# Attention with two of eight groups summed from the exps, and other work moved between its groups

### What is the reference?

```python
# x: (8, 2048, 1024)
q = (x @ Wq.T).reshape(b, t, 8, 256)
kv_latent = x @ Wkv_down.T                      # 64 wide
k = (kv_latent @ Wk_up.T).reshape(b, t, 8, 256)
v = (kv_latent @ Wv_up.T).reshape(b, t, 8, 256)
attn = softmax(einsum('bqhd,bkhd->bhqk', q, k) / 16, axis=-1)
out = einsum('bhqk,bkhd->bqhd', attn, v).reshape(b, t, 2048) @ Wo.T
...
h = silu(einsum('bsd,hd->bsh', x, wg)) * einsum('bsd,hd->bsh', x, wu)
return einsum('bsh,dh->bsd', h, wd)             # hidden width 3072
...
x = x + attention(layernorm(x))
x = x + ffn(layernorm(x))
```

### What does the change do?

Per unit from the second on, groups 2 and 3 get no sum of two exps on VectorE; TensorE multiplies both exps of such a group by ones, four matmuls in place of two. The exp buffers of these groups are released by TensorE. Queries, projections, residuals, mean, mean of squares, variance and rstd stand at other groups.

```diff
@@ -149,6 +149,13 @@
     def hid_at(c, tb):
         o = (c % NHALF) * T + tb * 512
         return hid[:, o:o + 512]
+
+    def added(n):
+
+        return n < 8 or n % 8 not in (2, 3)
+
+    def sums_to(n):
+        return sum(added(i) for i in range(n + 1))
 
     with nc.Block() as block:
 
@@ -363,12 +370,18 @@
 
             def weights(n):
 
-                e.wait_ge(v_pr, n + 1)
                 if n >= 8 and n % 8 == 0:
                     e.wait_ge(v_den, n // 8)
-                for hd in (0, 1):
-                    m = e.matmul(UD[hd * 64:hd * 64 + 64, :], ones, PR[n % NR][:, hd * 512:(hd + 1) * 512],
-                                 start=(n % 8 == 0), stop=(n % 8 == 7))
+                if added(n):
+                    e.wait_ge(v_pr, sums_to(n))
+                    tiles = [PR[n % NR]]
+                else:
+                    e.wait_ge(a_exp, 2 * n + 2)
+                    tiles = [PT[2 * n % NP], PT[(2 * n + 1) % NP]]
+                for P in tiles:
+                    for hd in (0, 1):
+                        m = e.matmul(UD[hd * 64:hd * 64 + 64, :], ones, P[:, hd * 512:(hd + 1) * 512],
+                                     start=(n % 8 == 0), stop=(n % 8 == 7))
                 m.then_inc(p_den, 1)
 
             def project(tb, o, M, lo=0, hi=NPAIR):
@@ -460,37 +473,41 @@
                 w = tb * NCH
                 for g in range(8):
                     attend(u, g)
-                    if g in (0, 1) and u + 1 < NU:
+                    if g in (0, 1, 3) and u + 1 < NU:
                         if p == 0:
                             e.wait_ge(v_msb, NPAIR)
+                            e.wait_ge(v_var, NTB + tb)
                         else:
-                            e.wait_ge(v_wo, w + 3 * p - 1)
-                        queries(u + 1, M0, (0, 2)[g], (2, 8)[g])
-                    if p == 0 and g in (4, 5):
-                        e.wait_ge(v_var, NTB + tb)
-                        project(tb, 0, M1, 2 * g - 8, 2 * g - 6)
-                    if p == 0 and g in (6, 7):
+                            e.wait_ge(v_wo, w + (0, 2, 4, 7)[p])
+                        queries(u + 1, M0, {0: 0, 1: 2, 3: 6}[g], {0: 2, 1: 6, 3: 8}[g])
+                    if p == 0 and g == 6:
+                        project(tb, 0, M1)
+                    if p == 0 and g == 7:
                         e.wait_ge(v_qp, u + 2)
-                        project(tb, 1, M0, 2 * g - 12, 2 * g - 10)
+                        project(tb, 1, M0)
                     if p in (1, 2):
                         o = 3 * p - 1
-                        if g == 3:
-                            e.wait_ge(v_wo, w + o)
-                            project(tb, o, M1)
-                        if g in (4, 5):
+                        if g == 4:
+                            e.wait_ge(v_wo, w + o - 1)
+                            project(tb, o, M1, 0, 3)
+                        if g == 5:
+                            project(tb, o, M1, 3, 4)
                             e.wait_ge(v_qp, u + 2)
-                            project(tb, o + 1, M0, 2 * g - 8, 2 * g - 6)
-                        if g in (6, 7):
+                            project(tb, o + 1, M0, 0, 2)
+                        if g == 6:
+                            project(tb, o + 1, M0, 2, 4)
+                        if g == 7:
                             e.wait_ge(v_wo, w + o + 1)
-                            project(tb, o + 2, M1, 2 * g - 12, 2 * g - 10)
-                    if p == 3 and g in (3, 4):
+                            project(tb, o + 2, M1)
+                    if p == 3 and g in (4, 5):
                         e.wait_ge(v_wo, w + NCH)
                         e.wait_ge(g_xb, w + NCH)
-                        mean(NTB + tb, M1, 4 * g - 12, 4 * g - 8)
-                    if p == 3 and g in (5, 6):
-                        e.wait_ge(v_mean, tb + 1)
+                        mean(NTB + tb, M1, 4 * g - 16, 4 * g - 12)
+                    if p == 3 and g in (6, 7):
+                        if u + 1 < NU:
+                            e.wait_ge(v_qp, u + 2)
                         e.wait_ge(g_sq, w + NCH)
-                        mean_sq(NTB + tb, M1, SQ2, 4 * g - 20, 4 * g - 16)
+                        mean_sq(NTB + tb, M0, SQ2, 4 * g - 24, 4 * g - 20)
 
             def gate_up(n):
                 c, tb = FFN_UNITS[n]
@@ -580,7 +597,11 @@
                 e.wait_ge(p_s, s + 1)
                 if s >= NP:
                     e.wait_ge(p_pv, s - NP + 1)
-                    e.wait_ge(v_pr, (s - NP) // 2 + 1)
+                    n = (s - NP) // 2
+                    if added(n):
+                        e.wait_ge(v_pr, sums_to(n))
+                    else:
+                        e.wait_ge(p_den, n + 1)
                 e.activation(PT[s % NP], PS[s % 2], AF.Exp, scale=SC_ATTN).then_inc(a_exp, 1)
 
             square(0)
@@ -597,9 +618,10 @@
                     rstd(tb + 1)
             for s in range(NKC, NSTEP):
                 u, kc = s // NKC, s % NKC
-                if u >= NPAIR and u % NPAIR == NPAIR - 1 and kc == 15:
-                    rstd(NTB + u // NPAIR - 1)
+                if u >= 2 * NPAIR and u % NPAIR == 0 and kc == 6:
+                    rstd(NTB + u // NPAIR - 2)
                 expo(s)
+            rstd(2 * NTB - 2)
 
             def silu(n):
                 e.wait_ge(p_gate, n + 1)
@@ -779,7 +801,12 @@
             for u in range(1, NU):
                 tb, p = u // NPAIR - 1, u % NPAIR
                 for g in range(8):
-                    pair_sum(u * 8 + g - 1)
+                    if g == 0 and p == 0 and tb > 0:
+                        second_var(tb - 1, M0)
+                    if g == 0 and p == 1 and tb >= 0:
+                        residual(tb, 1, M0)
+                    if added(u * 8 + g - 1):
+                        pair_sum(u * 8 + g - 1)
                     if g == 0:
                         sums(u - 1)
                     if g == 2:
@@ -799,29 +826,29 @@
                         if p == 3 and g in (6, 7):
                             fold_o(g - 4)
                     else:
-                        if g == 2 and u + 1 < NU:
+                        if g == 4 and u + 1 < NU:
                             queries(u + 1, M0)
                         if p == 0:
                             if g == 5 and tb > 0:
                                 second_centre(tb - 1)
-                            if g == 6:
-                                residual(tb, 0, M1)
                             if g == 7:
                                 if tb > 0:
                                     second_norm(tb - 1)
-                                residual(tb, 1, M0)
+                                residual(tb, 0, M1)
                         if p in (1, 2):
                             o = 3 * p - 1
-                            if g == 4:
+                            if p == 2 and g == 0:
+                                residual(tb, 4, M1)
+                            if g == 6:
                                 residual(tb, o, M1)
-                            if g == 6:
+                            if g == 7:
                                 residual(tb, o + 1, M0)
-                            if g == 7:
-                                residual(tb, o + 2, M1)
-                        if p == 3 and g == 5:
+                        if p == 3 and g == 0:
+                            residual(tb, 7, M1)
+                        if p == 3 and g == 6:
                             second_mean(tb, M1)
-                        if p == 3 and g == 7:
-                            second_var(tb, M1)
+
+            second_var(NTB - 2, M0)
             pair_sum(NSTEP // 2 - 1)
 
             def hidden(n):
```

### What did one profiled run look like?

How to read it: one execution, slowest core, us unless ns; L and a number is a source line. 1 busy time by engine, 2 the same in 40 slices (tenths; PEclk the granted TensorE clock), 3 DMA queues, 4 the chain that set the end, 5 groups by cost and what they waited for, 6 DMA issues and landing times.

```text
span 883.6 us, 14041 instructions; the slowest of 8 cores (879.9 to 883.6 us)
## 1 busy us (share of the span) xinstructions
PE 813.4 (92%) x4600; PEld 344.9 (39%) x4600; DVE 377.0 (43%) x480; ACT 327.8 (37%) x388; POOL 102.1 (12%) x152
## 2 busy tenths in 40 slices
PE   7788887887987788899999999999999999999998
PEld 3333332332332233344444444444444444444443
DVE  2475765885776677575121121222221211212222
ACT  1467887876787688523111111000011111110000
POOL 7000001220140033002100000000200000000000
PEclk9799999998899899999999999999999999999999
DMA  8999921000000002107712122000382212001223
GB/s 125 162 173 204 250 70 57 2 1 1 1 2 1 1 1 25 26 1 111 126 27 48 27 47 47 1 1 1 45 135 36 47 25 48 1 1 48 96 95 143
DMA packets 25762, 49.91 MB, mean 56 GB/s; under 512 B 1760, under 2 KB 5856, under 8 KB 25696
## 3 DMA queue, kind: packets, MB, share of 16 engines
q0 software_dynamic: 17264, 32.25, 23.5%
q1 hardware_dynamic: 8432, 16.78, 5.7%
HBM read 72.88 MB, written 8.39 MB: 92 GB/s over the span
## 4 chain that ended last, share of the span: by engine, by line
PE 73%; ACT 8%; issue 8%; DVE 8%; DMA 2%; POOL 0%; ACTq 0%; DVEq 0%; POOLq 0%
PE pm L554 19%; PE ps L508 13%; PE ps L513 13%; ACT att L584 8%; PE pu L508 6%; PE pu L513 6%; PE ps L344 4%; PE pu L359 3%; PE pm L380 3%; PE pm L331 2%; DMA xr<-wq 2%; DVE hid L743 2%; PE pu L370 1%; DVE pr L721 1%; PE pm L247 1%
## 5 line engine op out<-in xcount | busy, mean ns | idle before, releaser
L584 ACT ACTIVATE att<-ps 128x1024 bf16<-128x1024 f32 x256 | 245.1, 1025 | 83.7 <-PE ps L344 68.4
L554 PE MATMUL pm<-hid,att 128*128 128x512 bf16 x768 | 166.1, 379 | 2.4 <-DVE hid L833 2.4
L610 ACT ACTIVATE kva<-ps 128x512 bf16<-128x512 f32 x64 | 38.1, 597 | 249.0 <-PE ps L508 249.0
L344 PE MATMUL ps<-att,kva 64*128 64x512 bf16 x512 | 94.0, 395 | 31.7 <-ACT att L584 26.9
L833 DVE SCALAR_TENSOR_TENSOR hid<-ps,kva 128x512 bf16<-128x512 f32 x64 | 44.1, 691 | 159.4 <-PE ps L513 159.4
L554 PEld LDWEIGHTS pm<-hid,att 128*128 128x128 bf16 x768 | 75.0, 98 | 93.4 <-issue 3.3
L865 DVE TENSOR_TENSOR xr<-pm,xr 128x512 f32<-128x512 f32 x64 | 44.2, 691 | 124.2 <-PE pm L554 124.2
L359 PE MATMUL pu<-att,kvt 128*64 128x512 bf16 x512 | 79.2, 400 | 2.3 <-ACT att L584 2.2
L721 DVE TENSOR_TENSOR pr<-att 128x1024 bf16<-128x1024 bf16 x85 | 61.7, 729 | 35.9 <-ACT att L584 35.5
L344 PEld LDWEIGHTS ps<-att,kva 64*128 64x128 bf16 x512 | 25.6, 94 | 106.9 <-issue 106.2
L508 PE MATMUL ps<-xh,wgu 128*128 128x512 bf16 x256 | 61.7, 385 | 0.0
(11 more groups left out here) (99 smaller groups left out, 713.4 us busy)
## 6 DMA issues: line engine op xcount, KB each, us to landing
xr<-x SPq DMA_DIRECT2D x4, 2048.0 KB, 18.1
out<-xr SPq DMA_DIRECT2D x7, 1024.0 KB, 4.4
att<-wd POOLq DMA_DIRECT2D x24, 256.0 KB, 12.5
xh<-x POOLq DMA_DIRECT2D x4, 1024.0 KB, 25.6
xr<-wq POOLq DMA_DIRECT2D x8, 512.0 KB, 41.4
hid<-wo POOLq DMA_DIRECT2D x8, 512.0 KB, 66.8
wgu<-wg POOLq DMA_DIRECT2D x12, 256.0 KB, 5.0
wgu<-wu POOLq DMA_DIRECT2D x12, 256.0 KB, 5.7
```

The lines of the kernel that those rows point to most:

```text
L344: m = e.matmul(PS[s % 2][:, hd * 512:(hd + 1) * 512], kva[hd * 64:hd * 64 + 64, kc * 128:(kc + 1) * 128], QP[u % 2][hd * 64:hd * 64 + 64, ...
L554: m = e.matmul((M0, M1)[i % 2], WD[:, c * 1024 + o * 128:c * 1024 + (o + 1) * 128], hid_at(c, tb), start=(c == 0), stop=(c == NHALF - 1))
L584: e.activation(PT[s % NP], PS[s % 2], AF.Exp, scale=SC_ATTN).then_inc(a_exp, 1)
L610: e.activation(SILU[n % 4], GU[n % 3][0], AF.Silu, scale=INV127).then_inc(a_silu, 1)
```

### How fast was the old version?

| what | value |
|---|---|
| time, median of 3 runs | 887.86 us (885.7 to 1018.17) |
| the profiled execution's own time | 885.19 us |
| its span (slowest core) | 883.6 us |
| TensorE matmul busy | 813.4 us, 92% |
| VectorE busy | 377.0 us, 43% |
| ScalarE busy | 327.8 us, 37% |
| exps of 128x1024 (L584) | 256, mean 1025 ns |
| 402 to 883 us (feed-forward): TensorE busy | 476.01 of 481 us |

### What happened to the run time?

New time over old: 0.9717, so faster.

The kernel after takes 861.58 us (median) against 886.78 us before, measured side by side: a ratio of 0.9717, 95% interval 0.969 to 0.9744, so 2.8% or 25 us less. One execution of each kernel (1018.17 and 895.22 us) fell into a slower state that both kernels show now and then, and the ratio leaves these out. The profiled execution took 861.34 us, its slowest core spans 859.7 us.

The account below looks back on a forecast made before the run. Attention was taken as bound by waits, with no engine full, and the later TensorE-busy stage as unchanged. Gains of 9.9, 5.9 and some 9 us make 25 us; less half of 9.6 us, net 20 us: 868 us, range 852 to 888.

Parts of the forecast that it names:

- the prize was ScalarE's waiting: Attention, 120 to 362 us: no engine is full; ScalarE waits 38.1 us for scores and 9.9 us for pair sums.
- the 9.9 us for pair sums: Attention: ScalarE's waits for VectorE's pair sums that free an exp buffer; expected to go nearly whole.
- the projection's wait, 5.9 us: Attention: TensorE's waits for the attended values before projecting; expected to go nearly whole with the projection two groups later.
- ScalarE's 9 us: Attention: some 9 of ScalarE's 38.1 us for scores go, covering projection's wait, slow clock and six-step piece of queries.
- the second variance and ScalarE's rstd off the end of a block: End of a block in attention: the change moves both pieces away; no size was given.
- 25 us of gain: Attention: the 9.9 us, the 5.9 us and some 9 us of ScalarE's score waits, before the added matmuls.
- the added matmuls: TensorE in attention: two more pairs a unit, at most 9.6 us over twelve units, half reaching the end.
- The other side: TensorE's order is the limit, all 9.6 us count and moved pieces wait for residuals: 893 us; slower by over 2%, 0.05.

### Why was the prediction right, and which terms of its sum were wrong?

**The main cause.** The kernel became 25 us faster (ratio 0.9717, 0.969 to 0.9744) because two pieces of side work no longer block TensorE's order where a block of four units begins and ends (a unit is 16 exps: one pair of heads on one block of 512 queries). Moving these two pieces alone, with all pair sums left on VectorE, gives 861.59 us, ratio 0.9725 (0.9706 to 0.9744). The one is the output projection in the first unit, which waited about 3 us each time for the attended values; starting it two groups later gives 877.51 us by itself. The other is the second layer norm in the last unit; there TensorE's mean of squares waited 1.5 us for a copy of the mean, and ScalarE's rstd, ahead of the last exp, left TensorE idle for 2.17 us. Moving it alone gives 871.2 us, from 886.09. Around these waits TensorE's granted clock also fell to half for some microseconds.

**The forecast held:** faster, 868 us with a range of 852 to 888, measured 861.58. That the prize was ScalarE's waiting, worst where a block begins, was right: the first units of the blocks, 21.5 to 23.7 us before, now take about 18, and the feed-forward stage kept its length. ScalarE's waits went from 52.0 to 30.2 us. That the time came out so near the forecast, with 25 us gained where 20 were forecast, is luck: the terms of the sum were wrong in both directions.

**Wrong: the 9.9 us for pair sums.** The prediction gave these waits the same origin as the projection's, VectorE's queue behind the reciprocals. It took the profile's row "ScalarE waited for VectorE's pair sums, 9.9 us" at its word and expected it to go nearly whole with two pair sums fewer a unit. With that part of the change alone the kernel took 881.67 us, 4.4 us less: the waits under that label fell from 13.9 us, counting both destinations of the sums, to 1.0, while those for scores rose from 38.1 to 46.1. The count of buffers would have told it. Eight exps are buffered, so the exp of step 12 in a unit needs the pair sum of group 2. In the trace before, that sum ended at 193.5 us and the exp began at 199.37. What ended with it was the scores, 0.21 us before the exp, and they had stood behind the mean of squares that waited for the copy of the mean. The pair sum that the label means is a later one, done at 199.33 us, which this exp does not need. It is the same in all ten waits with this label in the last three blocks, 13.6 us together: each exp began 0.21 us after its scores, and the pair sum that it needed had been done for over 5.7 us.

**Mis-sized and counted twice: the projection's wait, 5.9 us.** The row that the prediction read covers two of TensorE's three waits for the attended values; the third, 2.9 us, is in another row, since its attended values lie in another tensor. And while TensorE waits there, ScalarE waits for scores: it is one stall. The prediction added TensorE's 5.9 us to ScalarE's 9 us for "the projection's wait, the slow clock behind it and the six-step piece of queries", which holds it already. The late projection by itself brought 8.6 us net, about these 9 us alone, after the second units of the last two blocks gave back 1.5 and 2.4 us, in the mean of the cores, to a wait for a late residual.

**Missing: the second norm.** "It also takes the second variance and ScalarE's rstd off the end of a block" was written down without a price. It was the largest term: 14.9 us with the whole second norm moved (871.2 us), of which variance and rstd alone are 8.5 (878.71 against 887.21 us). So the prediction's 25 us of gain, before its deduction for the added matmuls, came out near the truth by a false term of 9.9 and a missing one of 14.9.

**Too dear: the added matmuls.** The prediction let 4.8 us of them reach the end. With the sums alone moved to TensorE, the third units of the blocks, which have none of the stalls, went from 17.7 to 17.9 us, at most 2.4 us over twelve units. In the whole change these units take 17.7 us, as before.

**The other side did not come, but its mechanism is real.** The prediction feared that moved pieces would wait anew for residuals and cost all of the gain. Its 893 us does not follow from its own terms: with no gain and all 9.6 us of added matmuls it would be 897 us. With the late projections alone such waits came at two places, 4.1 us in all; before they were 1.4 us, in the kernel after 0.8 us. And the change needs its sums for one thing: with all moves and no sums it took 864.4 us, 3 us more than with them, because VectorE's evictions of queries, which the change puts behind the reciprocals, came late in the second and third units of the blocks; there TensorE waited 4.8 us for them in six places.

**Why a wait of one piece costs more than itself.** TensorE works in order, so a projection that waits holds the next scores, and ScalarE starves behind them: 2.90 us of TensorE's wait stand beside 4.18 us of ScalarE's. The Trainium skill (PSUM — Partial Sum Buffer, section "Engine vs sequencer instructions") says that matmuls start and complete in program order; the trace agrees, scores, which need nothing new from VectorE, start 1.0 us after the blocked projection, at 220.51 us. Then the clock falls, too: in the stretches of 10 and 14 us that hold the waits of 2.17 and 2.90 us the granted clock averaged 0.83 and 0.76. From 219 to 225 us it was 0.50, and four matmuls took 1.06 us there that take 0.60 eight microseconds later. In the kernel after, without these stalls, it was 1.00 throughout the same units. The Trainium skill (TensorE: Matmul & The Clock Gate, section "What's actually happening") describes a gate with a state of 1.2 GHz and one of 2.4 GHz; the granted 0.50 and the near doubling agree with it.

### What carries over to other kernels?

Before a wait on several semaphores is priced, count by the program's buffers which event it needs, and look up when that event ended; if it was long done, the label is false and the time belongs to what blocks the other engine's order. Side work between the steps of a pipeline is free only where its inputs are ready when its turn comes: compare the length of the steps that have such a piece with those that have none, here 21 to 24 us against 17.7, and price the change by that difference. Over the six units concerned it comes to 25.4 us; they became 23.3 us shorter. Do not add the waits of two engines that stand in the same stall. Where a change has two halves, its time says nothing on which of them made the gain; here the sums, which looked like the main half, were worth little.

### What did the runs show of the hardware that had not been expected?

A stall of TensorE can be paid for twice, the second time by a lower granted clock in the unit behind it, but neither does every stall do this nor does it take one.

In the kernel before, on the slowest core, an idle spell of 2.17 us was followed by a granted clock of 0.83 in the next ten microseconds. With variance and rstd moved away, this spell is gone on all cores. Seven of them then kept the full clock to 211 us or longer, and the first units of the last two blocks, to which work was only added, became 1.0 and 1.3 us shorter in the means of the eight cores.

But in the same execution of the kernel before, another core (4) had the same spell of 2.17 us, up to 203.53 us, and kept its full clock:

```profile
203.00:216.00 13.00, 8.80 (x64) 3.22 (x64) 8.92 (x11) 9.86 (x11) 0.00 (x0) 1.00 0.01 3
```

Its unit there took 21.7 us, against 23.7 to 24.0 us on the five cores where the clock fell at that place. So the lower clock cost about 2 us there, and the spell alone does not decide on it.

And in the kernel after, TensorE never waits longer than 0.56 us in the last three blocks of attention, yet on the slowest core the clock fell to half in the last unit:

```profile
324.00:328.00 4.00, 2.65 (x18) 0.74 (x14) 2.46 (x4) 3.64 (x5) 3.20 (x4) 1.00 0.00 0
328.50:331.90 3.40, 3.40 (x18) 0.88 (x16) 1.62 (x2) 1.62 (x3) 2.52 (x5) 0.50 0.21 11
```

Ahead of it TensorE had been busy for 2.65 of 4 us, in short pieces between waits for ScalarE. The clock fell there on five of the eight cores; their last units took 18.8 to 19.0 us, those of the other three 17.5. What exactly makes the clock fall stays open.
